# A gated recurrence in chunks: gate projections between the state reads, state reads into other banks, two matmuls whose results nobody reads

### What is the reference?

```python
q = silu(conv(x @ Wq.T)); k = silu(conv(x @ Wk.T)) * scale; v = silu(conv(x @ Wv.T))
a = sigmoid(x @ Wa.T + ba)              # the gates of the state, per value channel
beta = sigmoid(x @ Wb.T + bb)
def step(S, ins):
    q_t, k_t, v_t, a_t, b_t = ins
    err = einsum('bhk,bhkv->bhv', k_t, S) - v_t
    S = a_t[:, :, None, :] * S - b_t[:, :, None, None] * k_t[..., None] * err[:, :, None, :]
    return S, einsum('bhk,bhkv->bhv', q_t, S)
_, o = scan(step, S0, (q, k, v, a, beta))
...
o = (layernorm(o) * sigmoid(x @ Wg.T)) @ Wo.T
```

### What was edited?

The four gate projections of a chunk leave the three slots and are issued one by one ahead of each of the last four groups of state reads; ScalarE takes them through the sigmoid together after its copies of the state. They are computed a chunk or two further ahead than before. The state reads go to `G_PS` (first half) and to `X_PS[1]` and `T_PS[1]` (second half) and no longer to `P_PS` and `G_PS`, so that the waits for the banks change. Ahead of the last turn of W, two matmuls of 128 x 128 by 512 columns write `T_PS[0]`, which the turn then overwrites.

```diff
-    SLOT = ((("a", 0, GATE), ("q", 0, RAW), ("k", 0, CONV), ("k", 1, CONV)),
-            (("a", 1, GATE), ("q", 1, RAW), ("k", 2, CONV), ("k", 3, CONV)),
-            (("a", 2, GATE), ("v", 0, RAW), ("q", 2, CONV), ("q", 3, CONV)),
-            (("a", 3, GATE), ("v", 5, RAW), ("v", 1, CONV), ("v", 2, CONV)),
-            (("a", 4, GATE), ("a", 5, GATE), ("v", 3, CONV), ("v", 4, CONV)),
-            (("a", 6, GATE), ("a", 7, GATE), ("v", 6, CONV), ("v", 7, CONV)))
+    RAW, CONV = "raw", "conv"
+    SLOT = ((("q", 0, RAW, 0), ("k", 0, CONV, 1), ("k", 1, CONV, 0)),
+            (("q", 1, RAW, 0), ("k", 2, CONV, 1), ("k", 3, CONV, 0)),
+            (("v", 0, RAW, 0), ("q", 2, CONV, 1), ("q", 3, CONV, 0)),
+            (("v", 5, RAW, 0), ("v", 1, CONV, 1), ("v", 2, CONV, 0)),
+            (("v", 3, CONV, 0), ("v", 4, CONV, 1)),
+            (("v", 6, CONV, 0), ("v", 7, CONV, 1)))
     TILES = [tile for slot in SLOT for tile in slot]
...
+    FILLERS = 2
...
-        XS_PS = ((P_PS[0][:, :], P_PS[1][:, :]), (G_PS[:, 0, :], G_PS[:, 1, :]))
+        XS_PS = ((G_PS[:, 0, :], G_PS[:, 1, :]), (flat(1), T_PS[1][:, :]))
...
+        def gate_count(at, k):
+            return at.n(4, k) + 8
+
+        def gate_window(at):
+            return At(at.it, (at.q + 3) // 2 * MCH)
+
+        def pe_gate(pe, at, g):
+            to = gate_window(at)
+            if g == 0:
+                pe.wait_ge(xn_in[to.par], (to.it + to.q // (2 * MCH)) * 16 + 16)
+            if g >= 2:
+                pe.wait_ge(gate_used, gate_count(at, g - 1))
+            n = 4 * (1 - at.q % 2) + g
+            for k in range(KC):
+                mm = pe.matmul(P_PS[g % 2][:, 0:TW], w_a[:, k, n * P:(n + 1) * P], xn_w[:, to.par, k, :, HALO:],
+                               start=(k == 0), stop=(k == KC - 1))
+            mm.then_inc(gate_done, 1)
...
+        def pe_project(pe, at, slot, first=False):
             par = at.par
-            for i in range(4 * slot, 4 * slot + 4):
-                kind, n, mode = TILES[i]
-                w_sb = {"q": w_q, "k": w_k, "v": w_v, "a": w_a}[kind]
+            for i in range(SLOT_AT[slot], SLOT_AT[slot + 1]):
+                kind, n, mode, bank = TILES[i]
+                w_sb = {"q": w_q, "k": w_k, "v": w_v}[kind]
                 if i == 0:
                     pe.wait_ge(xn_in[par], (at.it + at.q // (2 * MCH)) * 16 + 16)
                     pe.wait_ge(halo_done, at.w(1, 1))
-                if i >= 2 and TILES[i - 2][2] == CONV:
-                    pe.wait_ge(conv_done, at.w(NCONV, CONV_OF[i - 2] + 1))
+                same = [o for o in range(0 if first else SLOT_AT[3 * (slot // 3)], i) if TILES[o][3] == bank]
+                if not same:
+                    pe.wait_ge(gate_used, gate_count(At(0, -1) if first else At(at.it, at.q - MCH - 1 + slot // 3), 3 + bank))
+                elif TILES[same[-1]][2] == CONV:
+                    pe.wait_ge(conv_done, at.w(NCONV, CONV_OF[same[-1]] + 1))
                 else:
-                    pe.wait_ge(proj_used, at.w(NT, i - 1))
-                lo, hi = {"q": (0, TH - 1), "k": (1, TH), "v": (1, TH), "a": (HALO, TH)}[kind]
+                    pe.wait_ge(proj_used, at.w(NT, same[-1] + 1))
...
-                    pe.wait_ge(s_dve, at.n(2, 1, back=1))
+                    pe.wait_ge(xs_used, at.n(3, 2))
...
-                pe.wait_ge(s_dve, at.n(2, 2, back=1))
+                pe.wait_ge(xs_used, at.n(3, 3))
...
-            if b4 == 0 and r == 1:
+            if b4 == 0 and r == 0:
                 pe.wait_ge(c_copied, nxt.n(4, 2))
-            if b4 == 0:
-                pe.wait_ge(s_act, at.n(6, 2 * r + 2))
+                pe.wait_ge(s_act, at.n(6, 4))
+            elif b4 == 0:
+                pe.wait_ge(kt_copied, nxt.n(2, 2))
+                pe.wait_ge(gram_copied, nxt.n(1, 1))
+                pe.wait_ge(s_dve, at.n(2, 2))
...
+        def pe_fill(pe, count):
+            for i in range(count):
+                pe.matmul(T_PS[0][:, :], id_sb[:, :], w_q[:, 0, :], start=True, stop=True)
+
         def pe_chunk(pe, at):
             nxt, nwin = at.next(), at.next_window()
             slot = 3 * at.m
-            pe.wait_ge(xs_used, at.n(2, 1))
             pe_project(pe, nwin, slot)
-            pe.wait_ge(xs_used, at.n(2, 2))
+            pe.wait_ge(xs_used, at.n(3, 1))
...
+            pe_fill(pe, FILLERS)
...
             for b4 in range(4):
+                if b4 < 2:
+                    pe.wait_ge(s_act, at.n(6, b4 + 1))
+                pe_gate(pe, at, b4)
                 pe_state_read(pe, at, 1, b4)
...
+        def act_gate(act, at, g):
+            to = gate_window(at)
+            n = 4 * (1 - at.q % 2) + g
+            act.wait_ge(gate_done, gate_count(at, g + 1))
+            nc.scalar.activation(Aw[:, to.par, n % 2, n // 2 * B:(n // 2 + 1) * B, :],
+                                 P_PS[g % 2][:, 0:TW].rearrange("p (b t) -> p b t", b=B), ACT.Sigmoid,
+                                 bias=b_a[:, n:n + 1]).then_inc(gate_used, 1)
...
             for f in range(6):
                 act_state(act, at, f)
+            for g in range(4):
+                act_gate(act, at, g)
...
-            pool.wait_ge(proj_used, at.w(NT, NT))
+            pool.wait_ge(gate_used, gate_count(At(at.it, at.q - at.m - MCH), 4))
...
-            dve_scale_reads(dve, own, at, 1, ST, CT, XO).then_inc(xs_used, 1)
+            for hh in (1, 0):
+                dve_scale_reads(dve, own, at, 1, hh, ST, CT, XO).then_inc(xs_used, 1)
```

More of the change, by code:

```diff
@@ L242, in recurrence @@
     TH = WT + HALO
-    RAW, CONV, GATE = "raw", "conv", "gate"
-    SLOT = ((("a", 0, GATE), ("q", 0, RAW), ("k", 0, CONV), ("k", 1, CONV)),
-            (("a", 1, GATE), ("q", 1, RAW), ("k", 2, CONV), ("k", 3, CONV)),
-            (("a", 2, GATE), ("v", 0, RAW), ("q", 2, CONV), ("q", 3, CONV)),
-            (("a", 3, GATE), ("v", 5, RAW), ("v", 1, CONV), ("v", 2, CONV)),
-            (("a", 4, GATE), ("a", 5, GATE), ("v", 3, CONV), ("v", 4, CONV)),
-            (("a", 6, GATE), ("a", 7, GATE), ("v", 6, CONV), ("v", 7, CONV)))
+    RAW, CONV = "raw", "conv"
[5 more added lines that the diff above has]
+            (("v", 6, CONV, 0), ("v", 7, CONV, 1)))
     TILES = [tile for slot in SLOT for tile in slot]
+    SLOT_AT = [sum(len(slot) for slot in SLOT[:n]) for n in range(len(SLOT) + 1)]
     CONV_GROUPS = ((("k", 0), ("k", 1)), (("k", 2), ("k", 3)), (("q", 2), ("q", 3)), (("q", 0), ("q", 1), ("v", 0)),
@@ L323, in recurrence @@
                              "c_copied", "o_copied", "s_act", "halo_done"))
-        dt_copied = sem("dt_copied")
+        dt_copied, gate_done, gate_used = sem("dt_copied"), sem("gate_done"), sem("gate_used")
         prod_ready, kb_ready, v_ready, cross_ready, dec_ready, c_ready, w_decayed, v_added = (sem(n) for n in (
@@ L398, in _ @@
                 dve.memset(xn_w[:, 0, :, :, 0:HALO], 0.0).then_inc(zeroed, 1)
-                init((dve, w_ready, 4), (dve, xs_used, 2), (dve, s_dve, 2), (dve, s_faded, 8), (dve, conv_done, NCONV))
+                init((dve, w_ready, 4), (dve, xs_used, 3), (dve, s_dve, 2), (dve, s_faded, 8), (dve, conv_done, NCONV))
             @block.scalar
@@ L410, in _ @@
                      (pe, xs_done, 2), (pe, spread_done, 3), (pe, gram_done, 1), (pe, kt_done, 2))
-        def pe_project(pe, at, slot):
+        def gate_count(at, k):
[14 more added lines that the diff above has]
+        def pe_project(pe, at, slot, first=False):
             par = at.par
-            for i in range(4 * slot, 4 * slot + 4):
-                kind, n, mode = TILES[i]
-                w_sb = {"q": w_q, "k": w_k, "v": w_v, "a": w_a}[kind]
+            for i in range(SLOT_AT[slot], SLOT_AT[slot + 1]):
+                kind, n, mode, bank = TILES[i]
+                w_sb = {"q": w_q, "k": w_k, "v": w_v}[kind]
                 if i == 0:
@@ L419, in pe_project @@
                     pe.wait_ge(halo_done, at.w(1, 1))
-                if i >= 2 and TILES[i - 2][2] == CONV:
-                    pe.wait_ge(conv_done, at.w(NCONV, CONV_OF[i - 2] + 1))
-                else:
-                    pe.wait_ge(proj_used, at.w(NT, i - 1))
-                lo, hi = {"q": (0, TH - 1), "k": (1, TH), "v": (1, TH), "a": (HALO, TH)}[kind]
+                same = [o for o in range(0 if first else SLOT_AT[3 * (slot // 3)], i) if TILES[o][3] == bank]
[3 more added lines that the diff above has]
+                    pe.wait_ge(conv_done, at.w(NCONV, CONV_OF[same[-1]] + 1))
+                else:
+                    pe.wait_ge(proj_used, at.w(NT, same[-1] + 1))
+                lo = {"q": 0, "k": 1, "v": 1}[kind]
                 for k in range(KC):
-                    mm = pe.matmul(P_PS[i % 2][:, 0:B * (hi - lo)], w_sb[:, k, n * P:(n + 1) * P], xn_w[:, par, k, :, lo:hi],
+                    mm = pe.matmul(P_PS[bank][:, 0:B * (TH - 1)], w_sb[:, k, n * P:(n + 1) * P], xn_w[:, par, k, :, lo:lo + TH - 1],
                                    start=(k == 0), stop=(k == KC - 1))
@@ L600, in conv_slot @@
```

(40 more changed lines are left out.)

### Where does the old version spend its time?

How to read it: one execution, slowest core, us unless ns; L and a number is a source line. 1 busy time by engine, 2 the same in 40 slices (tenths; PEclk the granted TensorE clock), 3 DMA queues, 4 the chain that set the end, 5 groups by cost and what they waited for, 6 DMA issues and landing times. The chain is left out here.

```text
span 4390.9 us, 71805 instructions
## 1 busy us (share of the span) xinstructions
PE 3690.7 (84%) x24772; PEld 2616.0 (60%) x24772; DVE 2446.1 (56%) x4626; ACT 1940.7 (44%) x3961; POOL 1734.9 (40%) x1911
## 2 busy tenths in 40 slices
PE   4888888888888888888899689798987797878887
PEld 2777777777777777777788354545453543435353
DVE  4566666666665666665555655545452636454362
ACT  4555555455555555554444343434341524334241
POOL 1556555565555565555122422323230504132140
PEclk8777877778877788777899889899998898988988
DMA  4001000000000000000322301010002000000000
GB/s 153 18 28 28 28 28 26 4 28 28 28 28 28 28 28 28 28 15 23 134 97 98 94 1 20 1 20 1 10 1 72 11 1 30 1 30 1 20 1 15
DMA packets 127494, 138.14 MB, mean 31 GB/s; under 512 B 76929, under 2 KB 106769, under 8 KB 120593
## 3 DMA queue, kind: packets, MB, share of 16 engines
q1 hardware_dynamic: 127120, 133.29, 10.0%
HBM read 92.10 MB, written 41.17 MB: 30 GB/s over the span
## 5 line engine op out<-in xcount | busy, mean ns | idle before, releaser
L1523 PE MATMUL f_mm<-f_wqkv,f_X 128*128 128x512 f32 x768 | 361.9, 617 | 95.0 <-ACT f_qk_all L1742 46.0
L1626 PE MATMUL f_mm<-f_cen,f_w 128*128 128x512 f32 x768 | 351.5, 618 | 30.8 <-ACT f_cen L1807 21.5
L1891 POOL TENSOR_TENSOR f_PR<-f_PR,f_rinv 128x1024 f32<-128x1024 f32 (+1 forms) x128 | 214.9, 1679 | 307.1 <-DVE f_rinv L1977 305.9
L858 DVE SCALAR_TENSOR_TENSOR r_conv<-r_p,r_cw,r_conv 128x256 f32<-128x256 f32 x612 | 286.1, 481 | 56.1 <-ACT r_conv L625 41.4
L1523 PEld LDWEIGHTS f_mm<-f_wqkv,f_X 128*128 128x128 f32 x768 | 142.4, 196 | 282.1 <-issue 186.6
L1626 PEld LDWEIGHTS f_mm<-f_cen,f_w 128*128 128x128 f32 x768 | 150.7, 198 | 234.7 <-issue 199.6
L1784 ACT ACTIVATE f_PR<-f_sim,f_nmax 128x256 f32<-128x256 f32 (+1 forms) x512 | 221.8, 445 | 145.3 <-DVE f_nmax L1959 128.4
L768 POOL TENSOR_TENSOR r_XO<-r_XO,r_V 128x256 f32<-128x256 f32 x96 | 66.8, 723 | 550.3 <-DVE r_XO L869 550.3
L1867 POOL TENSOR_TENSOR f_qk_all<-f_qk_all,f_sqr_rot 128x1024 f32<-128x1024 f32 x64 | 150.2, 2348 | 335.2 <-DVE f_sqr_rot L1933 335.2
L453 PE MATMUL r_t<-r_id,r_W 128*128 128x128 f32 x1024 | 156.4, 301 | 120.8 <-POOL r_W L774 79.3
L1882 POOL TENSOR_TENSOR f_X<-f_x_next,f_X 128x1024 f32<-128x1024 f32 x16 | 30.3, 1895 | 541.1 <-SPq L1684 309.1
(11 more groups left out here) (217 smaller groups left out, 9277.7 us busy)
## 6 DMA issues: line engine op xcount, KB each, us to landing
g_o_in<-o_d SPq DMA_DIRECT2D x18, 1024.0 KB, 5.9
r_bt<-beta_d SPq DMA_DIRECT2D x17, 1024.0 KB, 6.5
o_d<-r_V SPq DMA_DIRECT2D x16, 1024.0 KB, 4.5
r_KQ<-betak_d SPq DMA_DIRECT2D x34, 256.0 KB, 5.1
r_xn_w<-xn_d SPq DMA_DIRECT2D x18, 256.0 KB, 5.8
g_xn_in<-xn_d SPq DMA_DIRECT2D x18, 256.0 KB, 2.8
x_d<-g_x SPq DMA_DIRECT2D x17, 256.0 KB, 3.5
xf_d<-g_xf SPq DMA_DIRECT2D x17, 256.0 KB, 2.1
```

What stands on the lines that cost most here:

```text
L858: ins = dve.scalar_tensor_tensor(out=conv[:, s, :, :], in0=src[:, :, tap:tap + WT], scalar=c_w[:, cc, tap:tap + 1], in1=conv[:, s, :, :], ...
L1523: m = pe.matmul(b.ps[:, :], X[:, u, k, off:off + P], w_qkv[:, k, kind * INNER:(kind + 1) * INNER], start=(k == 0), stop=(k == KC - 1))
L1626: m = pe.matmul(b.ps[:, :], w_1[:, k, col:col + P], cen[:, u, k, :], start=(k == 0), stop=(k == KC - 1))
L1891: pool.tensor_tensor(pr, pr, ri, ALU.mult).then_inc(s["scaled"], 1)
```

### How long did it take before?

| | us |
|---|---|
| median of 3 runs | 4396.19 |
| the profiled execution, its own time | 4392.73 |
| span of the profile | 4390.9 |
| PE busy | 3690.7 (84%) |
| DVE busy | 2446.1 (56%) |
| ACT busy | 1940.7 (44%) |
| POOL busy | 1734.9 (40%) |
| PE busy, 1000 to 1288 us | 254.82 of 288 |
| DVE, ACT and POOL busy, 1000 to 1288 us | 186.78, 157.51 and 165.60 of 288 |
| granted TensorE clock, 1000 to 1288 us | 0.79 |

### What happened to the run time?

The edit cost 2.2% of the run time.

The changed kernel took 4506.34 us (median of four runs, 4452.73 to 4529.12), the kernel before 4393.48 us in the same comparison (4389.44 to 4399.71). The ratio is 1.0215, 95% interval 1.0121 to 1.0309. The runs of the changed kernel spread over 76 us, those before over 10 us; the mean granted clock of the changed kernel's runs was 0.852, 0.843, 0.838 and 0.836, from the fastest to the slowest. The profiled execution of the change is its fastest (4452.73 us), so its trace shows about half of the loss of the median.

The account below looks back on a forecast made before the run. It took the recurrence as a chain of 32 chunks held by TensorE and its hand-offs to the vector engines. Gates +5.3, banks +1.2, reads -3.5, later fall -1.2, rest -6.8: -5.0 us per chunk, 160 us, to 4230 us (4030 to 4390).

Parts of the forecast that it names:

- four gate projections at the end: On the path to the last read: +5.3 us per chunk; 4.3 us at the upper clock level, 8.3 at the lower.
- the new banks: At the first state reads, which wait for two more copies: an estimated +1.2 us per chunk.
- state reads at the upper clock level: Second half of the state reads: 7.0 us become 3.5 us if the clock rises, -3.5 us per chunk.
- a later fall of that clock: TensorE's clock, once up again, falls a little later than before: -1.2 us per chunk.
- what the projections leave free in the middle: Chunk's middle and start: earlier turns of W, no GpSimd wait, about 1 us at the start; -6.8 us per chunk.
- the clock is up again soon after the first gate projection: Last state reads: dense projections between them lift TensorE's clock from 0.50, called likeliest; reads -3.5 us per chunk.
- 2 us in each of two turns: Turns of W in the chunk's middle: 2 us gained in each of two; the third gains little.
- the 2.15 us between a W and its turn: Middle of the chunk: a turn of W begins 2.15 us after VectorE wrote W, because TensorE was still projecting.
- The wait of GpSimd for the projections: In every second chunk GpSimd no longer waits 3.56 us for the projections: 1.8 us per chunk gained.
- They fit into idle time: The fillers ahead of the last turn of W fit into TensorE's idle time.
- The other side: Clock stays at 0.50 through the mixed reads: 2.7 us more per chunk, near 4482 us; chance of slower 0.14.

### Why was the prediction wrong?

The prediction was 4230 us (4030 to 4390), and faster; the kernel took 4506.34 us, a ratio of 1.0215 (1.0121 to 1.0309). Per chunk it had added up 5.3 us for four gate projections at the end, 1.2 us for the new banks, 3.5 us less for state reads at the upper clock level, 1.2 us less for a later fall of that clock and 6.8 us less for what the projections leave free in the middle: 5.0 us less. The main cause is the move of the gate projections. With the gates back in their slots and all else of the change kept, the kernel took 4381.91 us, 124 us less, which is more than the whole loss of 113 us. The three parts, each put on top of the one before, are -86 us for the fillers (the two unused matmuls), +80 us for the banks and +124 us for the move: 118 us in all, beside a kernel before of 4388.56 us. The move costs in two places. At the end of a chunk the four projections stand on the path to the last state read, mostly at the lower clock: without these matmuls at all, which the kernel before does too, the changed kernel took 4257.14 us, 249 us less. In the middle of the odd chunks (of 32, counted from 0) TensorE is left with so little that the clock falls in 16 of 16 of them: with unused matmuls put there the kernel took 4415.03 us, 91 us less, none fell, and an odd chunk took 62.3 and not 66.7 us.

**The step that failed: "the clock is up again soon after the first gate projection".** The prediction let dense projections between the reads lift the granted clock, and took 3.5 us per chunk from the reads for it. So gates and reads together were to add 1.8 us per chunk. They took 15.48 us in 24 of 32 chunks and 8.36 us in 8, where the reads alone had taken 7.02 us: 6.7 us more in the mean. The difference, 4.9 us per chunk or 156 us, is most of the 220 us by which the profiled execution lies above the forecast (a span of 4451.0 us, against 4390.9 - 160). Measured, the last reads with their four gates took 15.36 us in a window of an odd chunk in which TensorE was busy for 15.36 us, at 0.50 throughout; in all odd and half of the even chunks the level was the same. With the fillers left out it stayed at 0.50 for 34.3 and 44.4 us on end, to the last read. The gates seem to have helped in the other direction only: in 8 even chunks of 51 to 55 us the clock was still up and stayed up, and with the gate matmuls left out no chunk kept it to its last read. Put back to back behind the last read, the four projections ran into the rise of the clock, taking 5.43 us where four at the lower level take 8.3; that kernel took 4422.87 us, 83 us less than the change. The Trainium skill, "TensorE: Matmul & The Clock Gate", section "What's actually happening", says that the clock depends on how busy TensorE has been recently; by the profile's own measure of busy the trace disagrees, since 15.36 us of 15.36 at 0.50 is as busy as it gets. (That measure has its limits: the ends of matmuls are modelled in it.)

**Not foreseen: the middle of the odd chunks.** The prediction took the time that the gates leave in the slots as pure gain. It is one in the even chunks: in chunk 18 VectorE had written the W of the third sub-step at 25.5 us and its turn began at 27.0 us; they now come at 22.7 and 22.8 us, so 4.2 us are gained, as forecast (2 us in each of two turns). The forecast had put the 2.15 us between a W and its turn down to projecting. In fact the last projection had ended at 1006.46 us, before W; the sums of products, a turn of the k rows and a wait of 0.38 us for ScalarE stood between, pushed back by the projections. The wait of GpSimd for the projections, 3.56 us in every second chunk, is gone as forecast too. In the odd chunks the three slots hold three, two and two projections (four each before). In chunk 17 TensorE is busy 7.94 of 11.60 us ahead of the third turn, waits 2.21 us for VectorE in that time, and the clock falls to 0.50. The turn takes 1.97 us (1.09 at the upper level), the cross terms 3.68 us (2.00), the fillers 3.78 us (1.98), and the last turn begins 39.2 us into the chunk, as it did before, with GpSimd's 5.0 us wait removed and the gain of the two turns spent. In three odd chunks the clock had fallen earlier and was up again ahead of the third turn; there the last turn begins at 33.5 us and the chunk takes 62.0 us, 5 to 6 us less than the others. The odd chunks grew from 62.2 to 66.7 us; the even ones stayed at 58.2 (59.0). The section "HAM oscillation — how this bites in real kernels" of the same page of the Trainium skill tells of a kernel that falls to the lower clock again in every tile, because its bursts of matmuls are parted by waits; the trace agrees in kind, with a wait of 2.1 to 2.2 us for VectorE just ahead of the fall in 13 of 16 odd chunks.

**The fillers were right in kind and too small in size.** "They fit into idle time", and 1.2 us for a later fall: put into the kernel before by themselves, they bring 86 us, 2.7 us per chunk, all of it in the even chunks (59.0 to 52.3 us). Taken out of the change they cost 100 us. In most of the change's odd chunks they are on the path, since they run at the lower level: 3.78 us in chunk 17, between the spread of the state and a turn that could have begun. But the clock comes up with them, at 37 to 41 us of the chunk, where without them it stays down to the last read.

**The banks were right in part.** The wait for two more copies ahead of the first read was put at 1.2 us and is 1.26 us per chunk (40.4 us over 32). But the new banks, with the gates in their old place and the fillers kept, cost 80 us against the fillers alone. The second half of that goes with a lower clock at the last reads, whose link to the wait is argued and was not tried.

**The other side.** The prediction's strongest way to slower, the clock at 0.50 through the mixed reads, ended near 4482 us with 0.14 for slower. That is what happened in 24 of 32 chunks, though the time near it is in part luck: the fall in the middle of the odd chunks, the longer cost of the banks and the gain of the fillers were not in that sum. The remaining error is in the chance: the trace before already showed TensorE fully busy and at 0.50 for the whole end of the chunk, and nothing in it showed that such a mix would leave that level.

What stays open is why the runs of this kernel differ by 76 us. Their mean granted clock goes with the time, from 0.852 in the fastest to 0.836 in the slowest. Even chunks of the one trace take 51.2 to 54.6 or 62.8 to 66.5 us by whether the clock stays up or falls at 38 to 44 us; that the number of such chunks differs from run to run fits both, but was not seen.

### What carries over to other kernels?

Read the granted clock beside the busy time of the stretch that you fill and of the stretch that you empty: work that looks like dead weight on TensorE may be what keeps its clock up, and a gap of 2 us on it can cost more than the work removed gives. A filler pays just ahead of a fall (two unused matmuls in an idle gap: 86 us), and useful work placed behind the fall pays double its price; mixed with the state reads it did not bring the clock back here. If projections are moved, test the fillers, the banks and the move each by itself: here one of three parts of the change was worth -2% and the other two more than took it back.

### What did the runs show of the hardware?

TensorE stays at its lower level through a long run of updates, state reads and gate projections though it never idles. The end of the even chunk 14 in the trace after has 22 us of it (start and end, us, busy time of PE, PEld, DVE, ACT and POOL with their counts, granted clock, DMA share, GB/s):

```profile
1053.00:1075.00 22.00, 22.00 (x156) 18.14 (x158) 5.41 (x12) 5.15 (x8) 2.32 (x5) 0.50 0.00 1
```

In this kernel the same instructions kept the level that they found, the lower one in 24 chunks and the upper one in 8. The timeline after has two gate projections with a group of reads between them, in chunk 17 and in chunk 18:

```profile
1250.34 2.07 PE L428 MATMUL r_p<-r_xn_w,r_wa 128*128 128x256 f32 x4
...
1254.19 2.07 PE L428 MATMUL r_p<-r_xn_w,r_wa 128*128 128x256 f32 x4
...
1308.65 1.13 PE L428 MATMUL r_p<-r_xn_w,r_wa 128*128 128x256 f32 x4
1310.72 1.13 PE L428 MATMUL r_p<-r_xn_w,r_wa 128*128 128x256 f32 x4
```

From the start of one to the start of the next it is 3.85 us in chunk 17, at 0.50 to the end, and 2.07 us in chunk 18, at 1.00 to the end.
